# Per-head sums of a ViT attention as split fp32r products, with the split on GpSimd, and a later load of one expert

**Profiler page.** One profiled execution on the slowest core, in us unless ns is written; L12 is line 12 of the kernel. 1 busy time (PEld: TensorE's weight loads), 2 busy tenths in 40 slices (PEclk: granted clock), 3 DMA queues, 4 the chain that ended last, 5 costly groups with the idle time before them and its releaser, 6 DMA issues.

```text
span 472.7 us, 10180 instructions
## 1 busy us (share of the span) xinstructions
PE 425.3 (90%) x3255; PEld 401.0 (85%) x3256; DVE 308.7 (65%) x560; ACT 244.4 (52%) x443; POOL 177.7 (38%) x256
## 2 busy tenths in 40 slices
PE   3899979999999999988996248999999999999992
PEld 3899978889899899877896247999999999999981
DVE  3677894474474564555665827778778887877860
ACT  3655655353353353324554046667667666766740
POOL 3777810000000000101331244666676666667642
PEclk9999999999999999997998559999999999999997
DMA  8655219300000000007916930111111111111100
GB/s 295 219 161 189 79 48 383 104 1 0 2 0 0 0 0 0 0 1 276 346 46 106 343 109 13 32 36 45 39 34 33 35 33 33 40 37 34 22 2 0
DMA packets 22296, 37.56 MB, mean 79 GB/s; under 512 B 4957, under 2 KB 15731, under 8 KB 22020
## 3 DMA queue, kind: packets, MB, share of 16 engines
q1 hardware_dynamic: 19780, 31.44, 20.7%
q0 software_dynamic: 2496, 5.87, 4.4%
HBM read 32.36 MB, written 5.92 MB: 81 GB/s over the span
## 4 chain that ended last, share of the span: by engine, by line
PE 79%; DVE 10%; DMA 3%; issue 3%; POOL 2%; ACT 1%; SPq 1%; DVEq 1%; POOLq 0%
PE bank L885 73%; PE bank L968 3%; DMA tab_add<-tok_b 1%; DVE g_tok L719 1%; PE bank L1086 1%; PE bank L934 1%; PE bank L1000 1%; DMA out<-o_sb,si 1%; POOL payload L387 1%; DVE bn L708 1%; DVE wq_lo L632 1%; DMA row<-rows_scratch,gi 1%; DVE x_sb L874 1%; DVE xhat L620 1%; POOL act_lo L424 0%
## 5 line engine op out<-in xcount | busy, mean ns | idle before, releaser
L885 PE MATMUL bank<-xT,w_s 128*128 128x128 f32 x832 | 98.4, 277 | 0.0
L885 PEld LDWEIGHTS bank<-xT,w_s 128*128 128x128 f32 x832 | 96.6, 194 | 0.0
L380 POOL TENSOR_TENSOR ol<-outT,oh 128x256 fp32r<-128x256 f32 x19 | 14.3, 757 | 167.8 <-ACT oh L493 167.8
L424 POOL TENSOR_TENSOR act_lo<-act_f,act_hi 128x640 fp32r<-128x640 f32 x26 | 40.3, 1549 | 49.6 <-ACT act_hi L565 35.2
L849 DVE TENSOR_TENSOR act_f<-bank,b_c 128x1024 f32<-128x1024 f32 x26 | 31.8, 1224 | 26.2 <-PE bank L885 26.0
L369 POOL TENSOR_TENSOR x_lo<-x_raw,x_hi 128x384 fp32r<-128x384 f32 x38 | 39.2, 1053 | 18.5 <-ACT x_hi L446 16.5
L885 PE MATMUL bank<-wemb_hi,x_lo 128*128 128x256 f32 x114 | 35.3, 310 | 7.1 <-POOL x_lo L369 7.0
L885 PE MATMUL bank<-w_hi,act_lo 128*128 128x256 f32 x130 | 41.5, 320 | 0.0
L885 PE MATMUL bank<-wff,act_f 128*128 x156 | 38.2, 381 | 1.3 <-DVE o_sb L864 0.7
L853 DVE TENSOR_TENSOR w_lo<-wff,w_hi 128x1280 fp32r<-128x1280 f32 x26 | 38.5, 1481 | 0.0
L562 ACT ACTIVATE act_f<-act_f 128x1024 f32<-128x1024 f32 x26 | 27.6, 1062 | 20.7 <-DVE act_f L849 20.7
(11 more groups left out here) (195 smaller groups left out, 1105.7 us busy)
## 6 DMA issues: line engine op xcount, KB each, us to landing
wff<-W SPq DMA_DIRECT2D x16, 1024.0 KB, 12.5
x_raw<-xin SPq DMA_DIRECT2D x19, 448.0 KB, 3.8
rows_scratch<-h_tok SPq DMA_DIRECT2D x4, 512.0 KB, 5.0
w_raw<-w_all SPq DMA_DIRECT2D x1, 1024.0 KB, 9.2
b_bc<-b SPq DMA_DIRECT2D x1, 1024.0 KB, 9.3
w_raw<-w_all SPq DMA_DIRECT2D x2, 384.0 KB, 4.1
row<-rows_scratch,gi POOLq DMA_INDIRECT x26, 2.8
out<-o_sb,si POOLq DMA_INDIRECT x26, 2.4
```

Source lines behind the costliest of these rows:

```text
L380: nc.gpsimd.tensor_tensor(ol[p][:], outT[:, :, bass.ds(i * P, P)], oh[p][:].bitcast(F32), ALU.subtract).then_inc(S.ol_ready, 1)
L424: nc.gpsimd.tensor_tensor(act_lo[p][:], act_f[p][:, KF - KS:, :], act_hi[p][:].bitcast(F32), ALU.subtract).then_inc(S.act_lo_ready, 1)
L885: return nc.tensor.matmul(o, lhsT, rhs, start=first, stop=last, skip_group_check=True)
```

**Starting point.**

| | before |
|---|---|
| measured time, median of 3 | 477.31 us |
| span of the profiled execution | 472.7 us |
| TensorE busy, whole span | 425.3 us (90%) |
| VectorE, ScalarE, GpSimd busy | 308.7, 244.4, 177.7 us |
| 100 to 200 us: TensorE, VectorE, ScalarE, GpSimd busy | 99.97, 54.34, 42.39, 0.61 us; granted clock 1.00 |
| feature-map products with `blk`, first to last | 71.9 to 198 us, 8 groups |
| loads of experts 2, 3, 4 issued | 214.4 to 222.2 us |
| busy share of the DMA engines, 232 to 236 and 236 to 240 us | 1.07 and 0.01 |

**Reference program.**

```python
def _feature_map(x, R):
    x = x / math.sqrt(HEAD_DIM)
    proj = jnp.einsum('bhnd,dm->bhnm', x, R)
    sq_norm = jnp.sum(x * x, axis=-1, keepdims=True)
    return jnp.exp(proj - 0.5 * sq_norm)
...
q_prime = _feature_map(q, R)
k_prime = _feature_map(k, R)
kv = jnp.einsum('bhnd,bhne->bhde', k_prime, v)
z = 1.0 / (jnp.sum(q_prime, axis=-1) + 1e-08)
out = jnp.einsum('bhnd,bhde,bhn->bhne', q_prime, kv, z)
```

**Patch.** The operands of the three head sums are split by GpSimd into a high fp32r part (a copy) and the rest (a subtraction), and `blk` becomes fp32r. Each float32 product becomes two fp32r products. In a feature map the sums come last, behind a wait for the split; the head sums of `qp` wait for its split. The split tiles take the space of expert 5, whose load moves behind the attention, to those of experts 2 to 4.

```diff
+        sums = Region(5 * EB + (0), 6 * EB)
+        sq_hi = [sums.put(f"sq_hi{c}", [P, KD, GC], F32R) for c in range(2)]
+        sq_lo = [sums.put(f"sq_lo{c}", [P, KD, GC], F32R) for c in range(2)]
+        qs_hi = sums.put("qs_hi", [P, KD, GC], F32R)
+        qs_lo = sums.put("qs_lo", [P, KD, GC], F32R)
...
-        blk = ph2.put("blk", [P, P], F32)
+        blk = ph2.put("blk", [P, P], F32R)
...
             load_expert(0, S.wff_in)
             load_expert(1, S.wff_in)
-            load_expert(5, S.wff_in)
             sp.wait_ge(S.out_ready, NG)
-            for e in range(2, 5):
+            for e in range(2, 6):
                 load_expert(e, S.wff_in)
...
+            def split_sums(i, p):
+                g, h = i, i - 1
+                if inside(h, NG):
+                    pool.wait_ge(S.qp_ready, h + 1)
+                    after(pool, S.s_mm, h)
+                    nc.gpsimd.tensor_tensor(spare[:], spare[:], spare[:], ALU.add)
+                    nc.gpsimd.tensor_copy(qs_hi[:], qp[1 - p][:]).then_inc(S.qs_hi_ready, 1)
+                    pool.wait_ge(S.qs_hi_ready, h + 1)
+                    nc.gpsimd.tensor_tensor(qs_lo[:], qp[1 - p][:], qs_hi[:].bitcast(F32), ALU.subtract).then_inc(S.qs_ready, 1)
+                if inside(g, NG):
+                    for c, (sq, ready, free) in enumerate(((s_q, S.sq_ready, S.fq_mm), (s_k, S.sk_ready, S.fk_mm))):
+                        pool.wait_ge(ready, g + 1)
+                        after(pool, free, g)
+                        nc.gpsimd.tensor_tensor(spare[:], spare[:], spare[:], ALU.add)
+                        nc.gpsimd.tensor_copy(sq_hi[c][:], sq[:]).then_inc(S.sums_hi_ready, 1)
+                        pool.wait_ge(S.sums_hi_ready, 2 * g + c + 1)
+                        nc.gpsimd.tensor_tensor(sq_lo[c][:], sq[:], sq_hi[c][:].bitcast(F32), ALU.subtract).then_inc(S.sums_ready, 1)
+            pipeline(pool, NG, 1, split_sums, 2)
...
+                after(act, S.sums_ready, 2 * (g - 1) + bias_row + 1)
...
+                    after(act, S.qs_ready, g - 1)
...
-            def feature(pair, hi, lo, sq, between=None):
+            def feature(g, pair, hi, lo, between=None):
                 for m in range(KD):
                     o = bank[pair][:, m, 0:GC]
-                    for n, (w, x) in enumerate(((r_lo, hi), (r_hi, lo), (r_hi, hi), (blk, sq))):
-                        ins = mm(o, w[:], x[:, m, :], n == 0, n == 3)
+                    for n, (w, x) in enumerate(((r_lo, hi), (r_hi, lo), (r_hi, hi))):
+                        mm(o, w[:], x[:, m, :], n == 0, False)
                         if between:
                             between(4 * m + n)
+                    if between:
+                        between(4 * m + 3)
+                pe.wait_ge(S.sums_ready, 2 * g + pair + 1)
+                for m in range(KD):
+                    for n, x in enumerate((sq_lo[pair], sq_hi[pair])):
+                        ins = mm(bank[pair][:, m, 0:GC], blk[:], x[:, m, :], False, n == 1)
                 return ins
...
                 if inside(h, NG):
-                    pe.wait_ge(S.qp_ready, h + 1)
+                    pe.wait_ge(S.qs_ready, h + 1)
                     after(pe, S.kv_ready, 2 * h)
                     for m in range(KD):
-                        ins = mm(bk(4 + m)[:, 0:GC], blk[:], qp[ph][:, m, :], True, True)
+                        for n, x in enumerate((qs_lo, qs_hi)):
+                            ins = mm(bk(4 + m)[:, 0:GC], blk[:], x[:, m, :], n == 0, n == 1)
                     ins.then_inc(S.s_mm, 1)
...
-                    feature(0, q_hi, q_lo, s_q).then_inc(S.fq_mm, 1)
+                    feature(g, 0, q_hi, q_lo).then_inc(S.fq_mm, 1)
...
-                    feature(1, k_hi, k_lo, s_k, first_half).then_inc(S.fk_mm, 1)
+                    feature(g, 1, k_hi, k_lo, first_half).then_inc(S.fk_mm, 1)
```

More of the change, by code:

```diff
@@ L266, in vit_kernel @@
             "xhat_T xn_hi_ready xn_lo_ready tail_zero bo_hi bo_ready "
-            "v_mm q_mm k_mm v_ready q_hi_ready q_lo_ready sq_ready k_hi_ready k_lo_ready sk_ready fq_mm fk_mm "
+            "v_mm q_mm k_mm v_ready q_hi_ready q_lo_ready sq_ready sums_hi_ready sums_ready qs_hi_ready qs_ready k_hi_ready k_lo_ready sk_ready fq_mm fk_mm "
             "qp_ready kp_ready pair_T pair_ready kv_mm kv_ready z_ready s_mm o_mm s_copied out_ready "
```

**Effect.** The edit saved 1.2% of the run time.

The changed kernel took 469.82 us (median of 4 runs, 468.63 to 473.89), the kernel before beside it 477.71 us (4 runs, 477.01 to 478.11). The ratio is 0.9875, 95% interval 0.9837 to 0.9913: 7.9 us less by the medians, 6.0 us by the ratio.

A forecast was written before the change was run, and what follows sets the result against it. TensorE was taken to bound the kernel through the eight attention groups. From 477.3 us, 11 saved and 3 given back, with up to 1 us of new small waits, gave 470.0 us, range 466.5 to 474.0.

The forecast's parts named there:

- The forecast's term for this: Attention groups: six head-sum products in a group save 0.23 us each, 1.4 us a group, 11 us in eight groups.
- The splits are hidden in all groups but the first: Steady-state groups: s_q's split ready at 172, products at 174.1 or later; qp's at 179.4, head sums near 181 us.
- the way to a slower kernel that the forecast named: Attention groups: 6 us splits, or GpSimd slowing VectorE, make groups longer than 17 us; about 483 us; slower had chance 0.09.
- The size of a split: GpSimd in each group: 3 us a split (subtraction 1.4, copy 1.2, small add and waits 0.3), 9 in 17 us.
- three splits one behind the other on GpSimd: First group: q, k and qp splits run until 77.8 where head sums started at 75.3; gives back 2.5 to 3.5 us.
- other instructions of it: VectorE in the groups: its low parts and reciprocals might be slowed by GpSimd, within the slower case of about 483 us.
- The late load is free: Expert 5 joins the loads of 214 to 236 us, whose queue then goes empty; counted as nothing.
- new small waits: Added to the sum, with no place named: up to 1 us.

The follow-up runs named there:

- With the longer split beside it: The changed kernel with one more GpSimd subtraction of 544 elements in each of a group's three splits: 473.9 us beside 476.63 us, ratio 0.994 (0.9907 to 0.9974).
- the repeated profile of the change: The changed kernel once more, with more rounds and nothing altered: 469.69 us (6 runs) beside 476.0 us, ratio 0.9898 (0.9859 to 0.9938).

**Why the prediction was right.**

**The main cause: shorter products on a TensorE that is never idle.** The six head-sum products of a group were float32 and are now two fp32r products each. Six middle groups went from 107.05 to 99.10 us, at the full granted clock and with TensorE busy throughout in both, which is 1.325 us a group and 0.22 us a product; over all eight groups that is 10.6 us. With the float32 products put back and everything else of the change kept, the six groups took 107.02 us again and the kernel 478.89 us beside 476.63 us for the kernel before (ratio 1.0066, 1.0029 to 1.0104). The forecast's term for this, read from distances between starts in the old trace, was 11 us: 0.4 us too high. The distances after are 0.13 to 0.14 us. The Trainium skill, FP8 and Floating Point Precision, section TensorE Precision Notes, says that a true float32 product makes four passes through the array; 0.49 us (0.27 + 0.22) beside 0.135 us is 3.6 times, near that.

**The splits are hidden in all groups but the first.** The forecast said so, from the distance between a ready operand and its product. (It had the head sums of qp start near 181 us in the kernel before, where the trace has 182.21; the slack was larger than it thought.) In a middle group the split of q ended 3.0 us before its product and that of qp 2.95 us. With one more subtraction, of 1.09 us, in each split GpSimd worked 60.63 instead of 42.18 us in the six groups and they stayed at 99.11 us. So the way to a slower kernel that the forecast named, GpSimd longer than a group or VectorE's reciprocals and low parts held up by it, did not come: the reciprocals stayed at 2.00 us, q's low part at 0.47 us.

**The size of a split was too high, and it did not change the outcome.** The forecast took 3 us: 1.4 for the subtraction, 1.2 for the copy, 0.3 for the rest. It is some 2.4 us: the subtraction took 1.45 to 1.49 as estimated from a longer one, the copy 0.68.

**The first group gives back about what was forecast, but not in the way forecast.** The forecast put 2.5 to 3.5 us on three splits one behind the other on GpSimd, the last of which holds up the head sums. The head sums do wait for that split, but GpSimd's queue is not the reason, and a slower clock comes into it. Three things make the loss:

1. TensorE waits for the split of qp, 1.80 us where its clock is up. GpSimd had ended the split before it 0.43 us earlier and stood idle until the exponential was there. So the new link runs from the exponential over its split to the head sums, and shorter splits of q and k would not have brought it forward.
2. TensorE waits for q's low part 2.19 us instead of 1.82: one VectorE subtraction ahead of it, which runs beside the first split, took 0.78 us instead of 0.42. The forecast named VectorE, but other instructions of it.
3. TensorE's granted clock falls to 0.50 (from 2.4 to 1.2 GHz) after one of its waits, for about 3 us. This was not in the forecast. The kernel before has it too, in one profile and not in the other, and its first group took 10.25 or 8.63 us.

What the start gives back shows between the first group's squares of q (`s_q`) and ScalarE's copy of the second group's head sums (the second `s_sb`). By the middle groups' rate these two groups should have saved 2.65 us. How much of it is lost depends on where the clock fell.

- Where it fell behind the wait for q's low part in both kernels, the stretch took 28.07 us before and 26.85 after, 1.2 us less: 1.4 us given back. The slower products ahead hide most of the split, for which TensorE then waits 0.79 us. With the float32 products put back and all else of the change kept, the clock fell there too and the stretch took 29.22 us, 1.15 us more than before.
- Where it stayed up behind that wait in both, the stretch took 26.45 us before and 27.85 after, 1.4 us more: 4.05 us given back. Of these, 2.6 us lie before the first copy of head sums (9.91 us against 8.63, with 1.3 us of shorter products in it). The other 1.4 us lie behind it (17.94 us against 17.82, with 1.3 us of shorter products in it), because the clock fell there, behind the wait of 1.80 us; where it had fallen earlier this part took 16.64 us.

The two profiles of each kernel give 2.7 us on average. How often each case comes, and so the mean over many executions, stays open. With float32 products and no wait for GpSimd in the first group, the clock fell behind the wait for q's low part, and the group took 10.61 us; that is 0.36 us more than the kernel before with the clock down, which is the second of the three things.

**The late load is free, as forecast.** With nothing but the load moved the ratio was 1.0026 (0.9991 to 1.006), and the stretch from the last copy of head sums to the first tile of the expert stage took 75.25 us, and 75.48 and 75.63 in the kernel before.

**The sum.** Each kernel was profiled twice. The second pair (spans 475.9 and 467.4 us) differs by these parts: up to the first `s_q` -1.47 us, to the second `s_sb` -0.22, six groups -7.95, from there to the first tile of the expert stage +0.51, from there to the end +0.63; together -8.50 us. The first term is no part of the change: the code there is the same, and that point lay between 67.86 and 69.38 us in the two profiles of the kernel before. In the first pair it was +1.05, and the clock fell in the changed kernel's first group alone; these two explain why that pair shows 5.3 us only. The forecast of 470.0 us was 7.3 us below the kernel before. The terms measured are 10.6 us saved instead of 11, some 2.7 us given back instead of 3, and in place of up to 1 us of new small waits 1.1 to 1.2 us after the attention: 6.7 us. The changed kernel's medians, 469.82 and 469.69 us, lie on the forecast. But the medians beside them put the saving at 7.9 and 6.3 us and the ratios (0.9875 and 0.9898) at 6.0 and 4.9. So the terms are about right, while the agreement to 0.2 us is luck.

**What stays open.** The 1.1 to 1.2 us after the attention. The expert stage, from its first tile to the end, took 195.7 to 195.9 us in three profiles without the splits and 196.4 to 196.6 us in five with them. Its first products run at the granted clock of 0.50 in all, and the clock comes back 1 to 2 us later in those with the splits. The stretch before it, from the last copy of head sums, took 75.3 to 75.6 us without the splits and 75.9 to 76.1 in four with them. No instruction there has changed, the late load alone doesn't do it, and no run shows the cause. In the fifth (float32 products and no wait for GpSimd in the first group) that stretch took 79.24 us: the clock fell behind a wait of TensorE of 1.66 us in the last group, which is 1.25 us with float32 head sums. Whether the slowest executions of the changed kernel, 472.7 to 473.9 us, hold the same fall, no profile shows.

**What to carry to other kernels.**

Where an engine was busy without a gap for a whole stage, as here, shorter instructions on it counted in full, and distances between starts in the old trace gave the gain to 4%. The work given to an idle engine was free in the steady state: the time from operand to use was longer than a split, and all splits of a round fitted into the round. Price the first round of the loop by itself, since nothing hides a new link of the chain there, and here waits of 1.8 to 2.2 us also brought the slower clock with them. Compare such a stretch only between profiles in which the clock fell at the same place. Where a point ahead of the change moves by 1.5 us from one execution to the next, compare stretches within the traces rather than whole spans, and profile the old kernel twice.

**What the hardware showed that was not expected.**

GpSimd held up one kind of VectorE instruction. The subtraction of 1x256 elements with both inputs in SBUF, just ahead of the attention:

In the kernel before, alone:

```profile
69.23 0.42 DVE L650 TENSOR_TENSOR bo_split<-bo_raw,bo_tmp 1x256 fp32r<-1x256 f32 x1
```

In the change, beside the first split:

```profile
70.03 0.74 POOL L395 CAST sq_hi<-s_q 128x592 fp32r<-128x592 f32 x1
...
70.27 0.78 DVE L675 TENSOR_TENSOR bo_split<-bo_raw,bo_tmp 1x256 fp32r<-1x256 f32 x1
```

With the longer split beside it:

```profile
70.41 1.15 POOL L399 TENSOR_TENSOR more<-s_q 128x544 fp32r<-128x544 f32 x1
...
70.64 1.20 DVE L680 TENSOR_TENSOR bo_split<-bo_raw,bo_tmp 1x256 fp32r<-1x256 f32 x1
```

In both cases, and in the repeated profile of the change, it ended 0.28 us after the GpSimd instruction that was running when it was due (70.77 to 71.05, and 71.56 to 71.84). In the groups, VectorE's instructions that take an input from PSUM, and the reciprocals with one input, kept their times to 0.01 us. The Trainium skill, GPSIMD Engine Reference, section Key points, says that GpSimd shares its SBUF interfaces with VectorE, with contention for instructions in a 2-port mode or with two SBUF inputs; for the two inputs these rows agree.

The clock of TensorE fell from 2.4 to 1.2 GHz behind its wait of some 2 us for q's low part in six of eight profiles. It stayed up in two, one of the kernel before and one of the change, with the same instructions ahead of it; these two have the earliest first `s_q` (67.86 and 67.91 us, the others 68.25 to 69.38). In the latter it fell behind the next wait, 1.80 us for the split of qp.
